# Softmax scaling in the attention head loop: one VectorE instruction becomes half VectorE, half ScalarE

## The chip, the cores and the metric

One Trainium2 chip, all 8 cores, each with 2 of the 16 samples and the same program. No core talks to another. The metric is device microseconds of the slowest core.

## The reference, cut to what matters

Per sample (2048 x 2048, f32): a gated feed-forward block, an attention block with 16 query heads and 4 key/value heads of 128 columns, and the feed-forward block again, each added to its input. The part that the change touches is the softmax in the attention block:

```python
logits = jnp.einsum('btkgh,bskh->bkgts', q * scale, k)
probs = jax.nn.softmax(logits.astype(jnp.float32), axis=-1).astype(logits.dtype)
encoded = jnp.einsum('bkgts,bskh->btkgh', probs, v)
encoded = encoded.reshape(B, T, N * H)
return jnp.dot(encoded, out_kernel)
```

with B = 2 samples a core, T = 2048, N = 16 heads, H = 128.

## The kernel before

`build_nc` emits one program. `ffn` (first block, x to xs1), `attn` (xs1 to xs2) and `ffn` (xs2 to y) follow each other with a barrier between. Every instruction goes through `b.op(engine, emit, reads, writes)`: it keeps for each key (such as `("xnbf", 0)`) the last writer and the readers since, and lets an instruction wait for the last writer of each key it reads, and for the last writer and the readers of each key it writes. A key stands for a whole buffer slot; two instructions that write different columns of one slot still wait for each other. Each engine runs its instructions in the order in which the program emits them.

`attn` handles a sample in three passes over 16 tiles of 128 rows. The first projects q and k (`a_proj`, L818, L824), normalises and rotates them (`rms_rope`) and writes q, transposed, to `qrope` in memory. The second projects v. The third, the head loop, loads a tile of q (`c2_load`), walks through the 16 heads, then multiplies the joined heads by the output weights (L995, 64 matmuls of 512 columns), adds the residual (L1002) and stores the tile through the ScalarE DMA queue.

One head has three parts:

- `c2_stage1(it, h)`: scores of 128 queries against 2048 keys in four matmuls (L884) into two PSUM tiles `pD0`, `pD1`; for each tile one exponential on ScalarE (L889, 1024 columns, a pointer operand as bias) into `probs[:, h % 2]` as bf16, with the row sum into `sacc`.
- `c2_stage2(it, h)`: on VectorE the two sums are added (`sums`, L899), inverted (`rsum`, L908), and the 2048 columns of `probs` multiplied by `rsum` into `xnbf[:, h % 2]` (L911); on TensorE 16 transposes of `xnbf` into the PSUM tile `pB` (L916); on VectorE two copies of 1024 columns from `pB` to `probsT` (L921, L925).
- `c2_stage2b(it, h)`: 16 accumulating matmuls with v (L934) and a copy into `encT` (L939).

They are emitted with heads one and two behind:

```python
for h in range(NH):
    c2_stage1(it, h)
    if h > 0:
        c2_stage2(it, h - 1)
    if h > 1:
        c2_stage2b(it, h - 2)
```

Of the kernel before, what the change touches and what calls it, by code (L numbers as in the profile page):

```python
# [11 lines left out]
AF = mybir.ActivationFunctionType  # L12
# [110 lines left out]
def build_nc(cfg):  # L123
    S, T, D, HF, HD = cfg["S"], cfg["T"], cfg["D"], cfg["HF"], cfg["HD"]
# [46 lines left out]
    with ExitStack() as st:  # L171
        b = B(nc, st)
# [9 lines left out]
        def PD(c):  # L182
# [10 lines left out]
            reads=[("ident",)], writes=[("ident",)])  # L193
# [13 lines left out]
        xnbf = sb("xnbf", [128, 2, max(D, CB)], BF16)  # L207
# [434 lines left out]
        def attn(src, src_name, dst, dst_name):  # L642
            with ExitStack() as sc:
# [3 lines left out]
                with ExitStack() as st_init:  # L647
# [11 lines left out]
                         writes=[("trow",)])  # L659
# [3 lines left out]
                         writes=[("irow",)])  # L663
                    b.op("vector", lambda e: e.tensor_single_scalar(rtmp[:, :], irow[:, :],
                                                                    64.0, ALU.is_ge),
                         reads=[("irow",)], writes=[("rtmp",)])
                    b.op("vector", lambda e: e.scalar_tensor_tensor(irow[:, :], rtmp[:, :], -64.0,
                                                                    irow[:, :], ALU.mult, ALU.add),
                         reads=[("rtmp",), ("irow",)], writes=[("irow",)])
                    b.op("vector", lambda e: e.tensor_scalar(rtmp[:, :], irow[:, :],  # L670
                                                             -LN1E4_LO / 64.0, None, ALU.mult),
                         reads=[("irow",)], writes=[("rtmp",)])
# [3 lines left out]
                         reads=[("irow",), ("rtmp",)], writes=[("irow",)])  # L676
                    b.op("scalar", lambda e: e.activation(irow[:, :], irow[:, :], AF.Exp),  # L677
                         reads=[("irow",)], writes=[("irow",)])
                    nstages = max(1, int(math.ceil(math.log2(max(2.0, T / TWO_PI)))))
                    for i in range(TT):  # L680
# [3 lines left out]
                            reads=[("trow",), ("irow",)], writes=[("pD0",)])  # L684
                        b.op("vector", lambda e: e.tensor_copy(wr1[:, :], pD0[:, 0:128]),
                             reads=[("pD0",)], writes=[("wr1",)])
                        b.op("vector", lambda e: e.memset(wr2[:, :], 0.0), writes=[("wr2",)])
                        for j in range(nstages - 1, -1, -1):
# [3 lines left out]
                                reads=[("wr1",)], writes=[("wr3",)])  # L692
                            b.op("vector", lambda e, cj=cj: e.scalar_tensor_tensor(
                                wr1[:, :], wr3[:, :], -cj, wr1[:, :], ALU.mult, ALU.add),
                                reads=[("wr3",), ("wr1",)], writes=[("wr1",)])
# [3 lines left out]
                                reads=[("wr3",), ("wr2",)], writes=[("wr2",)])  # L699
                        b.op("vector", lambda e: e.scalar_tensor_tensor(  # L700
                            wr1[:, :], wr2[:, :], -TWO_PI_LO, wr1[:, :], ALU.mult, ALU.add),
                            reads=[("wr2",), ("wr1",)], writes=[("wr1",)])
                        b.op("vector", lambda e: e.tensor_single_scalar(
                            wr3[:, :], wr1[:, :], PI_F, ALU.is_ge),
                            reads=[("wr1",)], writes=[("wr3",)])
                        b.op("vector", lambda e: e.scalar_tensor_tensor(
                            wr0[:, :], wr3[:, :], -TWO_PI_HI, wr1[:, :], ALU.mult, ALU.add),
                            reads=[("wr3",), ("wr1",)], writes=[("wr0",)])
                        b.op("scalar", lambda e, i=i: e.activation(
                            sinTM[:, i * 128:(i + 1) * 128], wr0[:, :], AF.Sin),  # L710
                            reads=[("wr0",)], writes=[("sinTM",)])
# [3 lines left out]
                            reads=[("sinTM",)], writes=[("sinTM",)])  # L715
                        b.op("vector", lambda e: e.tensor_scalar(
                            wr0[:, :], wr1[:, :], 1.0, PI_F / 2.0, ALU.mult, ALU.add),
                            reads=[("wr1",)], writes=[("wr0",)])
                        b.op("vector", lambda e: e.tensor_single_scalar(
                            wr3[:, :], wr0[:, :], PI_F, ALU.is_ge),  # L720
                            reads=[("wr0",)], writes=[("wr3",)])
                        b.op("vector", lambda e: e.scalar_tensor_tensor(
                            wr0[:, :], wr3[:, :], -TWO_PI_HI, wr0[:, :], ALU.mult, ALU.add),
                            reads=[("wr3",), ("wr0",)], writes=[("wr0",)])
                        b.op("scalar", lambda e, i=i: e.activation(
                            cosTM[:, i * 128:(i + 1) * 128], wr0[:, :], AF.Sin),
                            reads=[("wr0",)], writes=[("cosTM",)])
# [9 lines left out]
                rsum = sbl("rsum", [128, NH])  # L737
                probs = sbl("probs", [128, 2, max(T, D)], BF16)
# [156 lines left out]
                def c2_stage2(it, h):  # L895
                    kv = h // G
                    ps_ = h % 2
                    if NKB == 2:
                        b.op("vector", lambda e, h=h: e.tensor_tensor(  # L899
                            sums[:, h:h + 1], sacc[:, h % 2, 0:1], sacc[:, h % 2, 1:2],  # L900
                            ALU.add),
                            reads=[("sacc", h % 2, 0), ("sacc", h % 2, 1)],
                            writes=[("sums", h)])
                    else:
                        b.op("vector", lambda e, h=h: e.tensor_copy(
                            sums[:, h:h + 1], sacc[:, h % 2, 0:1]),
                            reads=[("sacc", h % 2, 0)], writes=[("sums", h)])
                    b.op("vector", lambda e, h=h: e.reciprocal(  # L908
                        rsum[:, h:h + 1], sums[:, h:h + 1]),
                        reads=[("sums", h)], writes=[("rsum", h)])  # L910
                    b.op("vector", lambda e, h=h, ps_=ps_: e.tensor_scalar(  # L911
                        xnbf[:, ps_, 0:T], probs[:, ps_, 0:T],
                        rsum[:, h:h + 1], None, ALU.mult),
                        reads=[("probs", ps_), ("rsum", h)], writes=[("xnbf", ps_)])
                    for c in range(TT):
                        b.op("tensor", lambda e, c=c, ps_=ps_: e.transpose(  # L916
                            pB[:, c * 128:(c + 1) * 128],
                            xnbf[:, ps_, c * 128:(c + 1) * 128], ident[:, :]),
                            reads=[("xnbf", ps_), ("ident",)], writes=[("pB",)])
                    half = T // 2  # L920
                    b.op("vector", lambda e, half=half, ps_=ps_: e.tensor_copy(  # L921
                        probsT[:, ps_, :, :].rearrange("p a b -> p (a b)")[:, 0:half],
                        pB[:, 0:half]),
                        reads=[("pB",)], writes=[("probsT", ps_)])
                    b.op("vector", lambda e, half=half, ps_=ps_: e.tensor_copy(  # L925
                        probsT[:, ps_, :, :].rearrange("p a b -> p (a b)")[:, half:T],
                        pB[:, half:T]),
                        reads=[("pB",)], writes=[("probsT", ps_)])
# [16 lines left out]
                for s in range(S):  # L945
# [11 lines left out]
                    for it in range(TT):  # L957
# [3 lines left out]
                        for kt in range(KT):  # L961
# [3 lines left out]
                                reads=[("xfm", slot), ("kvt",)], writes=[pvk])  # L965
                        if it + 1 < TT:
# [3 lines left out]
                            reads=[pvk], writes=[("v_tm", it)])  # L970
# [4 lines left out]
                    for it in range(TT):  # L975
# [4 lines left out]
                              reads=[(src_name, s, it)], writes=[tkey])  # L980
                        if it + 1 < TT:
                            c2_load(it + 1)
# [6 lines that stand above are left out]
                        c2_stage2(it, NH - 1)  # L989
                        c2_stage2b(it, NH - 2)  # L990
                        c2_stage2b(it, NH - 1)
                        for c in range(DC):
                            p, off, pk = PD(c)
                            for kt in range(NH):
# [4 lines left out]
                                    reads=[("wbig",)] + enc_reads, writes=[pk])  # L999
                        for c in range(DC):  # L1000
# [4 lines left out]
                                reads=[pk, tkey], writes=[("u1",)])  # L1005
                        b.dma("scalar", dst[s, it * 128:(it + 1) * 128, :], u1[:, 0:D],
                              reads=[("u1",)], writes=[(dst_name, s, it)])
# [34 lines left out]
```

How the kernel before makes its waits and increments, by code:

```python
    def _wait(self, eng, tok):  # L44
        if tok is None:
            return
        sem, val = tok
        d = self.waited[eng]
        k = id(sem)
        if d.get(k, 0) >= val:
            return
        getattr(self.nc, eng).wait_ge(sem, val)
        d[k] = val
# [25 lines left out]
    def op(self, eng, emit, reads=(), writes=()):  # L79
        skip = eng == "tensor"
        self._dep_waits(eng, reads, writes, skip_same=skip)
        inst = emit(getattr(self.nc, eng))
        self.cnt[eng] += 1
        inst.then_inc(self.sem[eng], 1)
        tok = (self.sem[eng], self.cnt[eng])
        self._record(tok, reads, writes)
        return tok
# [1 line left out]
    def dma(self, q, dst, src, reads=(), writes=()):  # L89
        Q = self.dmaq[q]
        i = Q["i"]
        Q["i"] = (i + 1) % len(Q["sems"])
        sem = Q["sems"][i]
        if Q["tot"][i]:
            self._wait(q, (sem, Q["tot"][i]))
        self._dep_waits(q, reads, writes)
        inst = getattr(self.nc, q).dma_start(dst, src)
        Q["tot"][i] += 16
        inst.then_inc(sem, 16)
        tok = (sem, Q["tot"][i])
        self._record(tok, reads, writes)
        return tok
```

## Time and profile before

| | us |
|---|---|
| median of 2 timed runs (10688.32 to 10749.89) | 10719.1 |
| the profiled execution's own time | 10503.69 |
| its span on the slowest core | 10502.1 |
| spans of the 8 cores | 10437.6 to 10502.1 |
| TensorE busy, of the span | 5479.3 (52%) |
| VectorE busy | 3481.2 (33%) |
| ScalarE busy | 2693.2 (26%) |

A row of the page or of an answer is read thus: PE is TensorE, PEld its weight loads, DVE is VectorE, ACT is ScalarE. `out<-in` are the program's names, `xN` a count. A busy engine is not one at its peak; idle time of an engine costs nothing unless the engine is on the chain that ends last. The granted clock (PEclk) is the share of TensorE's full clock that the chip gave in a stretch; 1.00 stands for 2.4 GHz and 0.50 for 1.2 GHz.

### The profile page before, as it was taken

The page shows a single profiled execution, that of the slowest core. Times are in us where ns is not written, and L with a number is a line of the kernel's source. Part 1 is how long each engine was busy: PE and PEld are TensorE (multiplying, and loading weights), DVE is VectorE, ACT ScalarE, POOL GpSimd, SP SyncE. Part 2 cuts the span into 40 slices and gives each one's busy share as a digit, 9 for nine tenths or more (in the row PEclk, how much of TensorE's full clock was granted, in tenths as well). Part 3 has the DMA queues.
Part 4 walks back from the last instruction along what each step waited for, and adds up shares of the span by engine and source line. Part 5 has one row for each costly group of instructions (what it writes and reads, how often), then busy time and mean ns, then how long its engine had stood idle before and what let it go on. Part 6 is the DMA issues. An engine that isn't in the chain of part 4 may idle for free.

```text
span 10502.1 us, 108015 instructions; the slowest of 8 cores (10437.6 to 10502.1 us)
## 1 busy us (share of the span) xinstructions
PE 5479.3 (52%) x35888; PEld 2744.1 (26%) x35888; DVE 3481.2 (33%) x6968; ACT 2693.2 (26%) x4732; POOL 179.2 (2%) x292
## 2 busy tenths in 40 slices
PE   2245666650004446777674455777764667676500
PEld 0111222220002223444442222444442222222100
DVE  1001011026663334454542334444443011110266
ACT  0011211212202222444441222444441211121222
POOL 0000000000000000000000000000000000000000
PEclk8677888875556768999996677999997888788755
DMA  8898545553311013000003004000004555455533
GB/s 144 151 204 215 187 167 199 189 140 146 139 47 47 35 47 95 29 31 31 31 19 82 33 35 108 31 31 31 27 25 101 184 194 190 161 209 181 142 145 135
DMA packets 211408, 1139.73 MB, mean 109 GB/s; under 512 B 18340, under 2 KB 92068, under 8 KB 137124
## 3 DMA queue, kind: packets, MB, share of 16 engines
q1 hardware_dynamic: 53000, 486.60, 12.8%
q10 hardware_dynamic: 48384, 453.01, 11.5%
q0 software_dynamic: 109472, 193.22, 11.3%
q8 instruction: 291, 4.77, 0.2%
q14 instruction: 261, 2.14, 0.1%
HBM read 1074.27 MB, written 218.10 MB: 123 GB/s over the span
## 4 chain that ended last, share of the span: by engine, by line
PE 38%; DVE 24%; DMA 15%; issue 9%; ACT 8%; another core or an unknown queue 3%; ACTq 1%; DVEq 1%; POOL 0%; POOLq 0%; SPq 0%
PE pC L392 7%; PE pB L916 6%; PE pD L818 5%; PE pD L501 5%; PE pD L552 5%; PE pD L995 4%; DVE xnbf L911 4%; DVE probsT_at L921 3%; DVE st L229 3%; ACT encT_at L749 3%; DMA win_y<-d2bf 2%; DMA win_xs<-d2w 2%; DMA win_y<-d1bf 2%; DMA win_xs<-d2bf 2%
## 5 line engine op out<-in xcount | busy, mean ns | idle before, releaser
L889 ACT ACTIVATE probs_at<-pD,cq_at 128x1024 bf16<-128x1024 f32 x1024 | 1140.5, 1114 | 1590.1 <-PE pD L884 770.4
L392 PE MATMUL pC<-wbig,xfm 128*128 128x512 bf16 x4096 | 969.3, 392 | 29.5 <-DVE xfm L254 29.5
L916 PE MATMUL pB<-ident,xnbf 128*128 128x128 bf16 x8192 | 579.9, 227 | 695.5 <-DVE xnbf L911 695.4
L254 DVE COPY xfm<-pB 128x2048 bf16<-128x2048 bf16 x128 | 156.8, 1225 | 1874.6 <-PE pB L247 1874.6
L916 PEld LDWEIGHTS pB<-ident,xnbf 128*128 128x128 bf16 x8192 | 501.0, 102 | 945.2 <-issue 945.2
L884 PE MATMUL pD<-k_fm_at,xfm 128*128 128x512 bf16 x2048 | 578.0, 402 | 96.5 <-ACT probs_at L889 54.5
L921 DVE COPY probsT_at<-pB 128x1024 bf16<-128x1024 bf16 x512 | 354.2, 692 | 711.0 <-PE pC L934 644.9
L934 PE MATMUL pC<-probsT_at,v_tm_at 128*128 128x128 bf16 x8192 | 566.7, 225 | 20.7 <-DVE probsT_at L925 20.3
L818 PE MATMUL pD<-wbig,xfm 128*128 128x512 bf16 x2048 | 528.7, 426 | 92.6 <-DMA wbig<-qk 92.6
L501 PE MATMUL pD<-win_xs,tfm_xs 128*2 128x512 bf16 x1024 | 319.6, 482 | 455.6 <-DMA win_xs<-d1w 283.7
L392 PEld LDWEIGHTS pC<-wbig,xfm 128*128 128x128 bf16 x4096 | 390.0, 100 | 552.2 <-issue 152.2
L934 PEld LDWEIGHTS pC<-probsT_at,v_tm_at 128*128 128x128 bf16 x8192 | 503.0, 101 | 26.1 <-issue 26.1
L240 DVE TENSOR_SCALAR nmr<-mu,rr 128x1 f32<-128x1 f32 x192 | 41.1, 214 | 1280.4 <-ACT rr L220 1280.4
L995 PE MATMUL pD<-wbig,encT_at 128*128 128x512 bf16 x2048 | 448.8, 380 | 21.3 <-DVE encT_at L939 21.3
L229 DVE BATCH_NORM_STATS2 st<-xt 128x6 f32<-128x512 f32 x512 | 354.6, 693 | 277.2 <-DMA xt<-xs 147.3
L749 ACT ACTIVATE encT_at<-probs_at 128x128 bf16<-128x128 bf16 x640 | 197.9, 309 | 954.9 <-DVE probs_at L833 592.3
L552 PE MATMUL pD<-win_xs,t2fm_xs 128*2 128x512 bf16 x1024 | 307.2, 468 | 244.0 <-DMA win_xs<-d2bf 128.9
L398 ACT ACTIVATE usig_xs<-pC 128x512 bf16<-128x512 f32 x128 | 76.5, 597 | 1388.5 <-PE pC L312 1257.8
L501 PE MATMUL pD<-win_y,tfm_y 128*2 128x512 bf16 x1024 | 307.1, 467 | 222.9 <-DMA win_y<-d1bf 220.3
L217 ACT ACTIVATE n<-n 128x1 f32<-128x1 f32 (+1 forms) x268 | 54.1, 202 | 1368.2 <-DVE n L214 1285.9
L911 DVE TENSOR_SCALAR xnbf<-probs_at,rsum_at 128x2048 bf16<-128x2048 bf16 x512 | 385.7, 753 | 57.4 <-DVE rsum_at L908 3.8
L681 PE MATMUL pD<-irow,trow 1*128 1x128 f32 x32 | 12.2, 482 | 736.3 <-ACT irow L677 584.7
(202 smaller groups left out, 6401.6 us busy)
## 6 DMA issues: line engine op xcount, KB each, us to landing
xt<-xs SPq DMA_DIRECT2D x160, 1024.0 KB, 7.9
xt<-x SPq DMA_DIRECT2D x64, 1024.0 KB, 9.7
xs<-u ACTq DMA_DIRECT2D x64, 1024.0 KB, 4.4
win_y<-d1bf SPq DMA_DIRECT2D x32, 2048.0 KB, 8.4
win_y<-d1bf ACTq DMA_DIRECT2D x32, 2048.0 KB, 9.2
win_y<-d2bf SPq DMA_DIRECT2D x32, 2048.0 KB, 8.8
win_y<-d2bf ACTq DMA_DIRECT2D x32, 2048.0 KB, 9.0
win_xs<-d1bf SPq DMA_DIRECT2D x24, 2048.0 KB, 8.8
```

The lines of the kernel that those rows point to most:

```text
L229: b.op("vector", lambda e, c=c: e.bn_stats(st6[0:rows, sl, c, :], src_ap[:, c * chunk:(c + 1) * chunk]), reads=[src_key], writes=[("st6", ...
L392: b.op("tensor", lambda e, c=c, kt=kt, p=p, fsl=fsl: e.matmul(p[:, 0:512], xfm[:, fsl, kt, :], wbig[:, kt, c * 512:(c + 1) * 512], start=( ...
L501: b.op("tensor", lambda e, kt=kt, slot=slot, p=p, off=off: e.matmul(p[0:2, off:off + 512], tfm[:, kt, :], win[:, slot, kt, :], start=(kt = ...
L552: b.op("tensor", lambda e, kt=kt, g=g, cc=cc, slot2=slot2, p=p, off=off: e.matmul(p[0:2, off:off + 512], t2fm[:, kt, :], win[:, slot2, g * ...
L818: b.op("tensor", lambda e, c=c, kt=kt, p=p, off=off, slot=slot: e.matmul(p[:, off:off + 512], xfm[:, slot, kt, :], wbig[:, kt, c * 512:(c ...
L884: b.op("tensor", lambda e, h=h, kb=kb, c=c, kv=kv, p=p, kch=kch, slot=slot: e.matmul(p[:, c * kch:(c + 1) * kch], xfm[:, slot, h, :], k_fm ...
L889: b.op("scalar", lambda e, it=it, h=h, kb=kb, p=p, ps_=ps_: e.activation(probs[:, ps_, kb * KB:(kb + 1) * KB], p[:, 0:KB], AF.Exp, bias=cq ...
L911: b.op("vector", lambda e, h=h, ps_=ps_: e.tensor_scalar(xnbf[:, ps_, 0:T], probs[:, ps_, 0:T], rsum[:, h:h + 1], None, ALU.mult), reads=[ ...
L916: b.op("tensor", lambda e, c=c, ps_=ps_: e.transpose(pB[:, c * 128:(c + 1) * 128], xnbf[:, ps_, c * 128:(c + 1) * 128], ident[:, :]), read ...
L921: b.op("vector", lambda e, half=half, ps_=ps_: e.tensor_copy(probsT[:, ps_, :, :].rearrange("p a b -> p (a b)")[:, 0:half], pB[:, 0:half]) ...
L934: b.op("tensor", lambda e, kt=kt, kv=kv, pv=pv, ps_=ps_: e.matmul(pv[:, 0:128], v_tm[:, kt, kv * 128:(kv + 1) * 128], probsT[:, ps_, kt, : ...
L995: b.op("tensor", lambda e, c=c, kt=kt, p=p, off=off: e.matmul(p[:, off:off + 512], encT[:, kt, :], wbig[:, kt, c * 512:(c + 1) * 512], sta ...
```

## The change

The multiplication of `probs` by `rsum` (L911) is cut at column 1024. VectorE does the first half as before. The second half is a ScalarE activation, Identity with `rsum` as its per-partition scale, which reads and writes the same keys. The other instructions and their order stay.

```diff
                     b.op("vector", lambda e, h=h, ps_=ps_: e.tensor_scalar(
-                        xnbf[:, ps_, 0:T], probs[:, ps_, 0:T],
+                        xnbf[:, ps_, 0:T // 2], probs[:, ps_, 0:T // 2],
                         rsum[:, h:h + 1], None, ALU.mult),
+                        reads=[("probs", ps_), ("rsum", h)], writes=[("xnbf", ps_)])
+                    b.op("scalar", lambda e, h=h, ps_=ps_: e.activation(
+                        xnbf[:, ps_, T // 2:T], probs[:, ps_, T // 2:T],
+                        AF.Identity, scale=rsum[:, h:h + 1]),
                         reads=[("probs", ps_), ("rsum", h)], writes=[("xnbf", ps_)])
```

## Rows read from the trace of the kernel before

**Rows 1.** The page's head and part 1: span; each engine's busy us, share, instructions.

```profile
span 10502.1 us, 108015 instructions; the slowest of 8 cores (10437.6 to 10502.1 us)
...
PE 5479.3 (52%) x35888; PEld 2744.1 (26%) x35888; DVE 3481.2 (33%) x6968; ACT 2693.2 (26%) x4732; POOL 179.2 (2%) x292
```

**Rows 2.** Groups of the first sample's head loop, 4105 to 5495 us: busy, mean ns, idle before.

```profile
L889 ACT ACTIVATE probs_at<-pD,cq_at 128x1024 bf16<-128x1024 f32 x504 | 561.4, 1114 | 788.1 <-PE pD L884 373.3 <-DVE u L1002 363.5 <-DVE sums_at L899 24.5
L916 PE MATMUL pB<-ident,xnbf 128*128 128x128 bf16 x4015 | 284.9, 228 | 340.2 <-DVE xnbf L911 340.2
```

**Rows 3.** The chain of waits from 5008 to 5070 us, shares by line.

```profile
by line: PE pB L916 24.9%; issue 20.4%; DVE xnbf L911 17.3%; DVE probsT_at L921 16.6%; DVE encT_at L939 6.3%; DVE rsum_at L908 4.0%; PE pC L934 3.9%; DVE probsT_at L925 2.5%; DVEq L52 2.4%; DVE sums_at L899 1.8%
```

**Rows 4.** Timeline of one head: start us, length us, engine, operation, idle before.

```profile
5010.20 1.11 ACT L889 ACTIVATE probs_at<-pD,cq_at 128x1024 bf16<-128x1024 f32 x1 [1.95 <-PE pD L884]
...
5010.68 0.16 DVE L908 RECIPROCAL rsum_at<-sums_at 128x1 f32<-128x1 f32 x1
5010.95 0.75 DVE L911 TENSOR_SCALAR xnbf<-probs_at,rsum_at 128x2048 bf16<-128x2048 bf16 x1
...
5011.50 1.11 ACT L889 ACTIVATE probs_at<-pD,cq_at 128x1024 bf16<-128x1024 f32 x1
...
5011.85 1.05 PE L916 MATMUL pB<-ident,xnbf 128*128 128x128 bf16 x16 [1.37 <-DVE xnbf L911]
5012.51 0.19 ACT L889 ACTIVATION_READ_ACCUMULATOR probs_at<-pD,cq_at 128x1 f32 x1
...
5012.74 1.06 PE L934 MATMUL pC<-probsT_at,v_tm_at 128*128 128x128 bf16 x16
5013.01 0.69 DVE L921 COPY probsT_at<-pB 128x1024 bf16<-128x1024 bf16 x1 [1.31 <-PE pC L934]
...
5013.64 1.03 PE L884 MATMUL pD<-k_fm_at,xfm 128*128 128x512 bf16 x4
5013.81 0.69 DVE L925 COPY probsT_at<-pB 128x1024 bf16<-128x1024 bf16 x1
5014.38 1.12 ACT L889 ACTIVATE probs_at<-pD,cq_at 128x1024 bf16<-128x1024 f32 x1 [1.68 <-PE pD L884]
```

**Rows 5.** Timeline: the output projections of two tiles in a row, as far as shown.

```profile
4982.69 13.97 PE L995 MATMUL pD<-wbig,encT_at 128*128 128x512 bf16 x64 [0.74 <-DVE encT_at L939]
...
5071.08 2.10 PE L995 MATMUL pD<-wbig,encT_at 128*128 128x512 bf16 x9 [0.65 <-DVE encT_at L939]
```

**Rows 6.** Groups elsewhere, as in rows 2: scaling on DVE, activations and table loads on ACT.

```profile
L911 DVE TENSOR_SCALAR xnbf<-probs_at,rsum_at 128x2048 bf16<-128x2048 bf16 x512 | 385.7, 753 | 57.4 <-DVE rsum_at L908 3.8
L780 DVE TENSOR_SCALAR xnbf<-probsT_at,rr 128x512 bf16<-128x512 bf16 x16 | 5.7, 353 | 2.8 <-DVE probsT_at L777 2.8
L806 ACT ACTIVATE xnbf<-xt,nmr,rr 128x2048 bf16<-128x2048 f32 x24 | 50.2, 2093 | 22.4 <-PE pD L818 10.2 <-PE pC L962 6.1 <-issue 5.4
L408 ACT ACTIVATE usig_y<-usig_y 128x2048 bf16<-128x2048 bf16 x16 | 30.5, 1909 | 1.5
L520 ACT ACT_TABLE_LOAD x10 | 12.8, 1283 | 17.2 <-PE pD L506 17.1
```

**Rows 7.** Timeline at a tile's start, where the granted clock is low.

```profile
5002.87 1.87 PE L916 MATMUL pB<-ident,xnbf 128*128 128x128 bf16 x16 [0.38 <-DVE xnbf L911]
...
5004.53 1.91 PE L884 MATMUL pD<-k_fm_at,xfm 128*128 128x512 bf16 x4
...
5005.74 1.12 ACT L889 ACTIVATE probs_at<-pD,cq_at 128x1024 bf16<-128x1024 f32 x1 [1.90 <-PE pD L884]
```

**Rows 8.** Busy us by stretch (head loop, tile's start, q/k projection), then granted clock, DMA share.

```profile
4922.00:4972.00 50.00, 34.02 (x435) 25.46 (x434) 30.48 (x72) 28.94 (x48) 0.00 (x0) 1.00 0.01 1
4999.00:5007.00 8.00, 5.52 (x25) 2.41 (x24) 2.92 (x8) 5.75 (x10) 0.00 (x0) 0.58 0.32 131
5500.00:5700.00 200.00, 75.03 (x471) 40.77 (x468) 51.53 (x106) 33.07 (x113) 2.28 (x2) 0.69 0.42 95
5800.00:6000.00 200.00, 101.02 (x502) 49.20 (x500) 69.25 (x143) 49.18 (x199) 0.00 (x0) 0.72 0.10 36
```

## The prediction, made before the changed kernel was run

> **What bounds the kernel now.** I read the page first: the profiled execution's span is 10502.1 us, and no engine is busy for much more than half of it [rows 1]. So no engine's total sets the time, and a stage has to be read by its waits. The change sits in the head loop of the attention stage. The groups of that stage, for the first of its two samples, come next [rows 2]: PE sat idle for 340.2 us in front of the transposes of L916, and DVE's `xnbf` (L911, the line that is changed) ended all of it. ACT, which gets new work, is idle for 788 us there; that is why the change looks affordable, and it is the number to distrust. The chain of waits for 62 us of pure head loop [rows 3] has transposes, `xnbf`, the `probsT` copies and the small DVE operations in it; L889, the exponentials, is not among the lines it lists. Today a head is a loop between PE and DVE: 16 transposes, two PSUM copies, `encT` copy, `sums`, `rsum`, scaling, the next head's transposes.
>
> The timeline of one head shows the order that decides [rows 4]. From one head's first exponential (5010.20) to the next head's (5014.38) is 4.18 us. Within it the scaling of the head before runs on DVE at 5010.95 for 0.75 us and the transposes start at 5011.85, 0.15 us after its end. But ACT is in the middle of *this* head's exponentials then: the second starts at 5011.50, and its accumulator read ends at 5012.51 + 0.19 = 5012.70. ACT's idle time lies behind that point, until the next scores arrive at 5014.38. It is not free when the scaling is due.
>
> A tile of 128 query rows has 16 heads, then the output projection; from one projection's start (4982.69) to the next one's (5071.08) is 88.4 us, and there are 32 tiles [rows 5].
>
> **The change, part by part.** *DVE's half.* The same operation took 353 ns for 512 columns and 753 ns for 2048 [rows 6]; the straight line between them gives 0.49 us for 1024, 0.27 us less per head.
>
> *ACT's half*, new, 512 instructions. No row has this form. The nearest is the exponential of L889, 1024 columns to bf16 with one pointer operand, 1114 ns [rows 2]. Half of the 2048-column activation of L408 gives 0.955 us; half of the Identity of L806, which takes a per-partition scale as the new one does, gives 1.05 us [rows 6]. I take 1.11, since halving leaves the fixed part out, and keep 0.955 for the range. So ACT's half alone costs more than DVE's whole did (0.75 us): even side by side it would be no gain.
>
> The Trainium skill, "ScalarE: Activation LUTs", section "Rules for kernel authors", says to multiply on VectorE, not ScalarE, being up to about three times faster in bf16; the trace agrees, 753 ns against 2093 ns for 2048 columns [rows 6]. From the same page's section "What ACT_TABLE_LOAD costs" (186 ns, 93 ns for one pointer operand, 0.833 ns a column) an estimate is 1132 ns, and the sum would be about 9 us longer by it.
>
> *Where it stands in the queue.* `c2_stage1(it, h)` is issued before `c2_stage2(it, h-1)`, so ACT's order becomes exponential, exponential (head h), scale (head h-1). Both halves also carry the key `("xnbf", ps_)` as a write, so the ACT half waits for DVE's; that is no price here, for DVE's half would end near 5010.95 + 0.49 = 5011.44, before ACT is free at 5012.70. Behind the new instruction on ACT stand only the next head's exponentials (and, once a tile, the output store); these wait for PE, and PE waits for the new instruction. PE takes its work in order too: scores of h, transposes of h-1, `encT` products of h-2, scores of h+1. So a new loop closes: exponentials, ACT half, transposes, products, scores, exponentials. DVE's copies run beside products and exponentials and fall off the path: the 0.27 us saved there is worth nothing. No DMA is moved.
>
> *One head at the full clock* [rows 4]: from the first exponential to the end of the second one's read 2.50 us; 0.10 us to the next instruction, as between the two exponentials; ACT half 1.11; 0.15 to PE, as now from DVE. The transposes thus start 3.86 us after the first exponential (now 1.65). From them the next exponential follows as now: 0.89 to the products, 0.90 to the scores, 0.74 to the exponential, 2.53 us. Sum 6.39, against 4.18: **+2.2 us**.
>
> *One head at half clock.* PE would work 2.8 us and wait 3.6 us per head. The granted clock is 1.00 in a stretch of head loop now, and 0.58 in the 8 us at a tile's start, where PE waited for copies and exponentials [rows 8]. There, 16 transposes take 1.87 us instead of 1.05, the scores behind them start 1.66 us after their start, not 0.89, and the exponential 1.21 us after the scores' start, not 0.74 [rows 7]. With the products like the transposes: 3.86 + 1.66 + 1.66 + 1.21 = 8.39 us, **+4.2 us**.
>
> *Which of the two.* The stage that projects q and k has PE busy for 0.38 to 0.51 of the time in bursts with waits between, and a granted clock of 0.69 to 0.72 [rows 8]; the new loop, 2.8 busy in 6.4 us, resembles that. At 0.70 the chip is at 1.2 GHz for 0.6 of the time and at 2.4 GHz for 0.4. If x of the heads run at half clock, 8.4x/(8.4x + 6.4(1-x)) = 0.6, so x = 0.53 and the mean head is 7.46 us, **+3.28 us**.
>
> The Trainium skill, "TensorE: Matmul & The Clock Gate", section "HAM oscillation — how this bites in real kernels", describes bursts with waits between whose clock falls in every round; by it alone every head would begin at half clock, which goes from the mean head towards the 8.39 us of the half clock; no run yet shows it for this loop.
>
> *A tile.* 15 heads' transposes stand behind a later head's exponentials: 15 x 3.28 = 49.2 us. The last head's has none behind it; there DVE half, hop, ACT half (0.49 + 0.10 + 1.11) replace 0.75: +0.95. The last transposes and two groups of products each cost 0.77 us more at half clock, for 0.53 of the cases: +1.2. The projection, 13.97 us, would begin at low clock after these waits; if for the 7 us or so that the low stretch lasts now at a tile's start, +3.5. Sum 54.9 us, times 32 tiles: **+1757 us**, or 10503.7 + 1757 = 12261 us on the profiled execution's own time. The median of the timed runs, 10719.1, lies 215 us above that execution; on that footing it is **12476, predicted 12480 us**.
>
> **The rivals.** *Full clock kept* (7%): 15 x 2.2 + 0.95 = 34 us a tile, +1090 us, 11590 (11810 on the median). For it: the 1.00 in the head loop now. Against it: PE's wait per head grows from 1.4 to 3.6 us.
>
> *Half clock throughout* (5%): 15 x 4.2 + 0.95 + 2.3 + 14 = 80 us a tile, +2570, 13070 (13290). Against it: transposes, products and scores make one unbroken block of over 5 us at half clock, and at the tile's start the clock was back within 8 us [rows 8].
>
> *Not slower* (3%): the halves run side by side. ACT would have to be free when `rsum` is ready, at 5010.9, so the exponentials would have to end 1.8 us sooner than they do [rows 4]; from there on `xnbf` is complete 1.11 us after `rsum` rather than 0.75, and the price is 0.36 x 512 = 184 us, 10690 (10900): +1.7%. With 0.955 us and the 0.27 saved on DVE it could come out even. Against it: the order of issue, and that ACT's row shows no gap there.
>
> *Table loads* (2%): if Identity and the exponential could not share ACT's table, two loads of 1283 ns [rows 6] would join each head: 2 x 1.283 x 512 = +1310 on top, 13570 (13790). Against it: Identity of L806 runs between logarithms and exponentials in this stage, and the loads that I saw stand around the Gelu of the feed-forward.
>
> **How the numbers follow.** My case has 83%. Its own spread: ACT half at 0.955 us, -80 us; a third of the heads at half clock rather than 0.53, -190; four fifths, +260; the profiled footing rather than the median, -215. That gives 12000 to 12750; I put 12000 to 12800, which leaves out the rivals, 17%, and little else. About 2% is what a measurement of this kernel can tell from no change. All cases but the third are slower by far more: slower 0.97; the third splits into same 0.02 and faster 0.01.
>
> **What would show it.** In the profile after: PE's idle time before the transposes is ended by ACT's `xnbf`, not DVE's, and is about twice as long; DVE's scaling means about 0.49 us and ACT's about 1.1; a head takes 6.4 or 8.4 us, rarely 4.2; in the chain of waits of a head loop L889 enters and the `probsT` copies leave; the granted clock of the head loop is near 0.7. If the clock stays at 1.00, my term for it is wrong and the time falls to about 11700; if PE's idle time is still ended by DVE, the queue argument is wrong altogether.

## The result, and the profile after

The changed kernel takes 12355.9 us (median of 11 runs, 12315.6 to 12466.6); the kernel before, measured beside it, 10637.9 us (10 runs). The ratio is 1.172, with a 95% interval of 1.165 to 1.179: slower by 17%. The ratio compares undisturbed runs alone: five of the ten of the kernel before lie within 1.5% of its fastest (10478 to 10625 us, mean 10555), while the other five, and the two behind the forecast's 10719 us with them, are slower. The forecast was 12480 us, 12000 to 12800. The profiled executions differ by 12344.1 - 10502.1 = 1842 us of span, where the sum had 1757.

First the page of the changed kernel: its head, and busy us of each engine with its share of the span. Beside [rows 1] no engine is busier in share, but for PE's weight loads (28% against 26%); the time is waiting, and PE's own work has become longer (6335 us against 5479) for the same 35888 matmuls.

```profile
span 12344.1 us, 109614 instructions; the slowest of 8 cores (12272.8 to 12344.1 us)
...
PE 6335.4 (51%) x35888; PEld 3422.8 (28%) x35888; DVE 3384.6 (27%) x6968; ACT 3225.4 (26%) x5244; POOL 178.5 (1%) x292
```

The groups of both samples' head loops (4090 to 9800 us), busy us, mean ns, and the idle time of the engine in front of them with what ended it. They answer [rows 2, 6].

```profile
L920 PE MATMUL pB<-ident,xnbf 128*128 128x128 bf16 x8192 | 864.3, 289 | 1708.5 <-ACT xnbf L915 1708.5
L915 ACT ACTIVATE xnbf<-probs_at,rsum_at 128x1024 bf16<-128x1024 bf16 x512 | 581.9, 1136 | 157.5 <-DVE xnbf L911 157.5
L911 DVE TENSOR_SCALAR xnbf<-probs_at,rsum_at 128x1024 bf16<-128x1024 bf16 x512 | 249.1, 486 | 57.4 <-DVE rsum_at L908 3.8
```

PE's idle time in front of the transposes, 340.2 us for the first sample's 251 heads seen before [rows 2], is 1708.5 us for 512 heads: 1.36 us a head became 3.34. It is ended by ACT's `xnbf` alone. One transpose went from 228 to 289 ns in the mean, the mark of a lower clock. ACT's half takes 1.136 us, DVE's 0.486. ACT's wait for DVE's half, 157.5 us, lies whole in the last head of each tile (4.92 us each), where no exponentials stand ahead; in the other 15 heads ACT does not wait for it.

The chain of waits over 62 us of head loop, shares by line, answers [rows 3]: the exponentials (L889) and ACT's half (L915) have come in, the `probsT` copies have gone, and the products (L938, 3.9% before) and the scores (L884) count now.

```profile
by line: issue 24.9%; PE pC L938 20.0%; PE pB L920 18.8%; ACT xnbf L915 13.5%; ACT probs_at L889 12.9%; PE pD L884 9.6%; ACTq L52 0.9%
```

The timeline of one head of the changed kernel, which answers [rows 4]: start us, length us, engine, operation, idle before.

```profile
5001.00 1.11 ACT L889 ACTIVATE probs_at<-pD,cq_at 128x1024 bf16<-128x1024 f32 x1 [4.28 <-PE pD L884]
5001.25 0.49 DVE L911 TENSOR_SCALAR xnbf<-probs_at,rsum_at 128x1024 bf16<-128x1024 bf16 x1
...
5002.30 1.11 ACT L889 ACTIVATE probs_at<-pD,cq_at 128x1024 bf16<-128x1024 f32 x1
5003.31 0.19 ACT L889 ACTIVATION_READ_ACCUMULATOR probs_at<-pD,cq_at 128x1 f32 x1
5003.40 1.14 ACT L915 ACTIVATE xnbf<-probs_at,rsum_at 128x1024 bf16<-128x1024 bf16 x1
...
5004.90 1.86 PE L920 MATMUL pB<-ident,xnbf 128*128 128x128 bf16 x16 [3.62 <-ACT xnbf L915]
...
5006.55 1.91 PE L938 MATMUL pC<-probsT_at,v_tm_at 128*128 128x128 bf16 x16
...
5008.26 1.91 PE L884 MATMUL pD<-k_fm_at,xfm 128*128 128x512 bf16 x4
...
5009.47 1.11 ACT L889 ACTIVATE probs_at<-pD,cq_at 128x1024 bf16<-128x1024 f32 x1 [4.93 <-PE pD L884]
```

DVE's half is done at 5001.74; ACT reaches its half only at 5003.40, behind both exponentials. This head takes 9.47 - 1.00 = 8.47 us, and PE stands still until ACT is through. From one output projection's start to the next one's is now 147.1 us, against 88.4 in [rows 5]:

```profile
4959.56 13.97 PE L999 MATMUL pD<-wbig,encT_at 128*128 128x512 bf16 x64 [0.54 <-DVE encT_at L943]
...
5106.68 0.59 PE L999 MATMUL pD<-wbig,encT_at 128*128 128x512 bf16 x2 [0.54 <-DVE encT_at L943]
```

Over all tiles the median of that distance is 146.8 us after and 89.1 before; 57.7 x 32 = 1846 us is the whole difference of the spans. The stretches ahead of, between and behind the two samples' head loops differ by 14 us at most, and by -4 us in sum.

### The profile page after: what moved, and what is told of

Its sections match the earlier page's. It is cut to its first block, busy times and chain, and to the rows that moved or that the text cites. A ratio compares the mean times of both kernels' runs of the same rounds, so it can differ in the third digit from the quotient of the medians.

```text
span 12344.1 us, 109614 instructions; the slowest of 8 cores (12272.8 to 12344.1 us)
## 1 busy us (share of the span) xinstructions
PE 6335.4 (51%) x35888; PEld 3422.8 (28%) x35888; DVE 3384.6 (27%) x6968; ACT 3225.4 (26%) x5244; POOL 178.5 (1%) x292
## 4 chain that ended last, share of the span: by engine, by line
PE 43%; ACT 15%; DMA 13%; DVE 13%; issue 11%; another core or an unknown queue 3%; ACTq 1%; DVEq 0%; POOL 0%; POOLq 0%; SPq 0%
PE pB L920 7%; PE pC L938 7%; PE pC L392 6%; ACT xnbf L915 4%; PE pD L818 4%; ACT probs_at L889 4%; PE pD L501 4%; PE pD L552 4%; PE pD L999 4%; PE pD L884 3%; DVE st L229 2%; ACT encT_at L749 2%; DMA win_y<-d2bf 2%; DMA win_xs<-d2w 2%
## 5 line engine op out<-in xcount | busy, mean ns | idle before, releaser
L889 ACT ACTIVATE probs_at<-pD,cq_at 128x1024 bf16<-128x1024 f32 x1024 | 1139.5, 1113 | 2751.7 <-PE pD L884 2703.4
L920 PE MATMUL pB<-ident,xnbf 128*128 128x128 bf16 x8192 | 864.3, 289 | 1708.5 <-ACT xnbf L915 1708.5
L920 PEld LDWEIGHTS pB<-ident,xnbf 128*128 128x128 bf16 x8192 | 745.2, 132 | 2039.9 <-issue 2039.9
L938 PE MATMUL pC<-probsT_at,v_tm_at 128*128 128x128 bf16 x8192 | 953.3, 308 | 2.4 <-DVE probsT_at L929 1.5
L938 PEld LDWEIGHTS pC<-probsT_at,v_tm_at 128*128 128x128 bf16 x8192 | 874.5, 147 | 9.9 <-issue 9.9
L884 PE MATMUL pD<-k_fm_at,xfm 128*128 128x512 bf16 x2048 | 792.1, 522 | 101.4 <-ACT probs_at L889 59.3
L915 ACT ACTIVATE xnbf<-probs_at,rsum_at 128x1024 bf16<-128x1024 bf16 x512 | 581.9, 1136 | 157.5 <-DVE xnbf L911 157.5
L398 ACT ACTIVATE usig_y<-pC 128x512 bf16<-128x512 f32 x128 | 76.4, 597 | 1237.0 <-PE pC L312 1236.9
```

Of the source, the lines that this page charges most:

```text
L884: b.op("tensor", lambda e, h=h, kb=kb, c=c, kv=kv, p=p, kch=kch, slot=slot: e.matmul(p[:, c * kch:(c + 1) * kch], xfm[:, slot, h, :], k_fm ...
L889: b.op("scalar", lambda e, it=it, h=h, kb=kb, p=p, ps_=ps_: e.activation(probs[:, ps_, kb * KB:(kb + 1) * KB], p[:, 0:KB], AF.Exp, bias=cq ...
L915: b.op("scalar", lambda e, h=h, ps_=ps_: e.activation(xnbf[:, ps_, T // 2:T], probs[:, ps_, T // 2:T], AF.Identity, scale=rsum[:, h:h + 1] ...
L920: b.op("tensor", lambda e, c=c, ps_=ps_: e.transpose(pB[:, c * 128:(c + 1) * 128], xnbf[:, ps_, c * 128:(c + 1) * 128], ident[:, :]), read ...
L938: b.op("tensor", lambda e, kt=kt, kv=kv, pv=pv, ps_=ps_: e.matmul(pv[:, 0:128], v_tm[:, kt, kv * 128:(kv + 1) * 128], probsT[:, ps_, kt, : ...
```

## Experiments

In what follows a head is the time from its first exponential to the next head's; its mean is over heads 4 to 14 of all 32 tiles of the slowest core, worked out from the starts of L889. It is 4.16 us before and 8.14 us after.

**Theory:** the ScalarE half waits in its in-order queue behind the next head's exponentials, so PE and ACT work in turns; PE's longer waits then bring its clock down, which makes its part longer too. **Rivals:** ScalarE is simply the slower multiplier, and the half waits for VectorE's half because of the shared key, wherever it stands; and the clock is a sign of the waits, not a price.

### ScalarE's share cut to two columns

```diff
-xnbf[:, ps_, 0:T // 2], probs[:, ps_, 0:T // 2],
+xnbf[:, ps_, 0:T - 2], probs[:, ps_, 0:T - 2],
-xnbf[:, ps_, T // 2:T], probs[:, ps_, T // 2:T],
+xnbf[:, ps_, T - 2:T], probs[:, ps_, T - 2:T],
```

> The changed kernel's order and waits, but ScalarE's share is 2 columns and VectorE's 2046. Theory (place in the queue): the transposes still wait for both exponentials of the next head; at the full clock a head is 2.50 + 0.10 + 0.2 + 0.15 + 2.53 = 5.5 us in place of 4.18, +1.3 x 15 x 32 = +630 us, about 11140; with the clock falling in part of the heads up to about 11800. Rival (ScalarE's length is the price): a short instruction costs some 0.3 us a head, about 10650.

Measured: 11686 us. The timeline of one head:

```profile
5054.82 0.19 ACT L889 ACTIVATION_READ_ACCUMULATOR probs_at<-pD,cq_at 128x1 f32 x1
5054.92 0.29 ACT L915 ACTIVATE xnbf<-probs_at,rsum_at 128x2 bf16<-128x2 bf16 x1
...
5055.56 1.86 PE L920 MATMUL pB<-ident,xnbf 128*128 128x128 bf16 x16 [2.78 <-ACT xnbf L915]
```

An instruction of 0.29 us on two columns costs 1180 us over the profiled execution before (one run), two thirds of the change's loss: PE waits 2.78 us for it, because it stands behind the exponentials. Heads take 5.58 us at the least (5.5 was expected) and 6.73 in the mean. ScalarE's speed as a multiplier explains the remaining third at most. The rival's 10650 us is out.

### The scaling emitted ahead of the exponentials

The part of `c2_stage2` up to the ScalarE half becomes `c2_scale`:

```diff
+                            if h > 0:
+                                c2_scale(it, h - 1)
                             c2_stage1(it, h)
                             if h > 0:
                                 c2_stage2(it, h - 1)
...
+                        c2_scale(it, NH - 1)
                         c2_stage2(it, NH - 1)
```

> The two halves of the scaling, with their sums and reciprocal, are emitted ahead of the next head's scores and exponentials; nothing else is moved, and the transposes stay where they are in TensorE's order. Theory (place in ScalarE's queue): the ScalarE half no longer stands behind two exponentials, so it costs only its own length in series with VectorE's half, 0.49 + 0.10 + 1.14 in place of 0.75 us, about +0.95 us a head, x 512 = +490 us on 10504: about 10990, heads of about 5.1 us, granted clock of the head loop near 1.00. Rival (ScalarE's slower multiplication and the wait between the halves are the price, wherever they stand): as the changed kernel, about 12340.

Measured: 11416 us (the profiled execution; a second run took 11509). From its timeline, a head at the full clock:

```profile
5004.28 0.49 DVE L911 TENSOR_SCALAR xnbf<-probs_at,rsum_at 128x1024 bf16<-128x1024 bf16 x1
...
5004.86 1.15 ACT L915 ACTIVATE xnbf<-probs_at,rsum_at 128x1024 bf16<-128x1024 bf16 x1 [1.83 <-DVE xnbf L911]
5005.92 1.10 ACT L889 ACTIVATE probs_at<-pD,cq_at 128x1024 bf16<-128x1024 f32 x1
...
5006.37 1.05 PE L922 MATMUL pB<-ident,xnbf 128*128 128x128 bf16 x16 [1.32 <-ACT xnbf L915]
...
5011.29 1.10 ACT L889 ACTIVATE probs_at<-pD,cq_at 128x1024 bf16<-128x1024 f32 x1
```

ACT's half now waits for DVE's alone. The time goes the way of the theory, 940 us under the changed kernel, so the rival's price wherever the halves stand is out; but it misses its 10990 by more than 400. Heads take 5.37 us where the clock is full (5.1 expected), and 5.85 in the mean, since the clock still falls. What is behind the 0.2 us too much follows with the order of waits, below.

### The same, with the halves independent

```diff
-                        reads=[("probs", ps_), ("rsum", h)], writes=[("xnbf", ps_)])
+                        reads=[("probs", ps_), ("rsum", h)], writes=[("xnbf2", ps_)])
...
-                            reads=[("xnbf", ps_), ("ident",)], writes=[("pB",)])
+                            reads=[("xnbf", ps_), ("xnbf2", ps_), ("ident",)], writes=[("pB",)])
```

> As the run before, and the ScalarE half has a key of its own, so that it doesn't wait for VectorE's half; the transposes wait for both. Theory: the halves run side by side, xnbf is complete about 1.14 us after rsum in place of 0.75, +0.36 to +0.40 us a head, x 512 = +184 to +205 us: about 10700, ratio 1.017 to 1.020. This is the best that this split can do. Rival (a split that truly runs in parallel is a gain): below 10504, heads under 4.18 us.

Measured: 10738 us, ratio 1.019 (1.003 to 1.035). Two rows of its timeline; the halves start 0.01 us apart:

```profile
5061.00 1.15 ACT L915 ACTIVATE xnbf<-probs_at,rsum_at 128x1024 bf16<-128x1024 bf16 x1 [2.15 <-DVE rsum_at L908]
5061.01 0.49 DVE L911 TENSOR_SCALAR xnbf<-probs_at,rsum_at 128x1024 bf16<-128x1024 bf16 x1
```

A head takes 4.56 us, 0.38 more than the usual 4.18, as 1.15 - 0.75 = 0.40 us says, and nearly every head takes the same. So with a cut at the middle the best is a small loss: ScalarE's half alone is longer than VectorE's whole. A smaller share for ScalarE beside VectorE's was not run. As an estimate, straight lines through 0.29 us for 2 columns and 1.14 for 1024 on ACT, and 0.49 for 1024 and 0.75 for 2048 on DVE, meet near 430 columns for ACT, with about 0.64 us on both, 0.11 less than DVE's whole.

Together with the experiment before, this one also shows that the shared key does cost time, once the queue place is mended: a head at the full clock is 4.56 us here and 5.16 in the series of both edits below. At the changed kernel's place it could not, as DVE's half is done 1.66 us before ACT's begins there.

### The order of the waits in front of the transposes

In the changed kernel the first transpose starts 5004.90 - (5003.40 + 1.14) = 0.36 us after the ScalarE half's end; the median over all 512 heads is 0.36 too. With the halves independent, and in [rows 4] after DVE's scaling, it is 0.15. The transposes wait for what they read, then for what they write. With `xnbf` last written by ScalarE, the wait for ScalarE comes first and one for VectorE, for the copies out of `pB`, stands behind it; before, one VectorE wait did for both. Naming `rsum` first turns the two round:

```diff
-                            reads=[("xnbf", ps_), ("ident",)], writes=[("pB",)])
+                            reads=[("rsum", h), ("xnbf", ps_), ("ident",)], writes=[("pB",)])
```

> The changed kernel; the transposes name rsum as their first read, so that TensorE first waits for VectorE (long done by then, and late enough to cover the copies out of pB as well) and last for ScalarE. In the changed kernel the ScalarE wait comes first and a VectorE wait for the copies stands behind it. Theory (the second wait, though already met, delays the transposes: from the end of ScalarE's half to the first transpose 0.36 us in the changed kernel, 0.15 in the run with own keys): 0.21 us a head less, x 512 = -108 us, about 12240. Rival (the 0.36 us is TensorE starting slowly after a long idle time): as the changed kernel, 12350, the gap still 0.36.

Measured: 12273 us, ratio 1.162 (1.153 to 1.171), against the changed kernel's 1.172 (1.165 to 1.179). All four of its runs (12206 to 12301 us) lie under the changed kernel's, but the intervals of the ratio overlap, so the whole time alone does not settle it. The timeline does:

```profile
5043.59 1.14 ACT L915 ACTIVATE xnbf<-probs_at,rsum_at 128x1024 bf16<-128x1024 bf16 x1
...
5044.87 1.87 PE L920 MATMUL pB<-ident,xnbf 128*128 128x128 bf16 x16 [3.40 <-ACT xnbf L915]
```

5044.87 - (5043.59 + 1.14) = 0.14 us after a wait of 3.40 us, and 0.14 to 0.15 in nearly every head: the long idle time is not what made the start slow. A head falls by 0.28 us to 7.86, and the tile from 146.8 to 142.5 us; 4.3 x 32 = 138 us in the head loops, against 108 expected. The medians of the whole time differ by 82 us.

The miss of the first reordering was then put to the test with both edits together:

> The first experiment (scaling emitted ahead of the next head's exponentials, halves in series), with the wait order of the fifth (rsum first, ScalarE last). The first one came out at 11415 where 10990 was expected: 5.37 us a head at the full clock and 5.85 in the mean. Theory (its miss is the trailing wait, 0.21 us, and the clock, which falls in part of the heads): 5.16 us a head at the full clock; 11300 if the clock falls as before, down to about 11000 if the shorter wait of TensorE keeps it up. Rival (the miss is something else in the series of the two halves): still 5.37 us a head at the full clock, about 11400.

Measured: 11332.5 us (one run). The shortest usual head is 5.16 us, as expected, so the series of the two halves holds nothing else of size; the mean is 5.49, since the clock went on falling. The trailing wait was 0.21 us of the miss, the clock the rest.

### TensorE kept at work while it waits

```diff
+                    for c in range(48):
+                        b.op("tensor", lambda e, c=c: e.transpose(
+                            pB[:, (c % TT) * 128:(c % TT + 1) * 128],
+                            ident[:, :], ident[:, :]),
+                            reads=[("ident",)], writes=[("pB",)])
                     for c in range(TT):
```

> The changed kernel with 48 extra transposes of the identity into pB ahead of each head's own transposes, which fill TensorE's wait with work whose result is overwritten. Theory (about 2.2 us of the 3.8 us that a head lost is the new loop, the rest the clock at 1.2 GHz): the granted clock of the head loop rises from 0.73 to near 1.00, 48 transposes take 2.7 us of the 3.6 us wait, and a head falls to about 6.4 us: about 11600. Rival (the clock is only a sign of the wait, not a price): no gain, 12340 or more.

Measured: 11461 us (one run), 895 under the changed kernel with 24576 more transposes. Over heads 4 to 14 the granted clock is 1.00. The timeline of one head:

```profile
5001.71 1.11 ACT L889 ACTIVATE probs_at<-pD,cq_at 128x1024 bf16<-128x1024 f32 x1 [2.67 <-PE pD L884]
...
5001.98 2.84 PE L920 MATMUL pB<-ident 128*128 128x128 bf16 x48
...
5004.12 1.14 ACT L915 ACTIVATE xnbf<-probs_at,rsum_at 128x1024 bf16<-128x1024 bf16 x1
5005.40 1.05 PE L925 MATMUL pB<-ident,xnbf 128*128 128x128 bf16 x16 [0.58 <-ACT xnbf L915]
5006.29 1.06 PE L943 MATMUL pC<-probsT_at,v_tm_at 128*128 128x128 bf16 x16
...
5007.93 1.11 ACT L889 ACTIVATE probs_at<-pD,cq_at 128x1024 bf16<-128x1024 f32 x1 [2.67 <-PE pD L884]
```

The 16 transposes are back at 1.05 us and a head takes 6.22 us. Here the extra transposes take over the VectorE wait for `pB`, so 0.14 us follows ACT's end; with the trailing wait's 0.21 us (5.37 - 5.16 above) a head at the full clock would be 6.43 us. So of the changed kernel's 8.14 us, 8.14 - 6.43 = 1.71 us is the clock, and of the whole loss per head, 8.14 - 4.16 = 3.98, the new loop is 2.27. The clock is a price, not only a sign.

In the page's slices of the changed kernel's head loop the granted clock is about 0.7. By stretch, its rows show where it is low: busy us of PE, PEld, DVE, ACT, POOL, then the granted clock, first for 62 us of head loop, then in turn for a wait, the block of work behind it, and so on.

```profile
5000.00:5062.00 62.00, 34.86 (x263) 25.82 (x260) 18.28 (x47) 27.55 (x40) 0.00 (x0) 0.72 0.00 1
...
5001.30:5004.80 3.50, 0.00 (x0) 0.00 (x0) 0.44 (x1) 3.14 (x5) 0.00 (x0) 0.81 0.00 0
5004.90:5010.10 5.20, 5.20 (x36) 3.80 (x36) 2.39 (x6) 0.63 (x1) 0.00 (x0) 0.50 0.01 3
5010.20:5013.30 3.10, 0.00 (x0) 0.00 (x0) 0.00 (x0) 2.71 (x5) 0.00 (x0) 0.99 0.00 0
5013.40:5017.80 4.40, 4.40 (x36) 3.47 (x36) 2.18 (x6) 0.27 (x1) 0.00 (x0) 0.61 0.00 0
5017.90:5021.40 3.50, 0.00 (x0) 0.00 (x0) 0.11 (x1) 3.08 (x5) 0.00 (x0) 0.87 0.00 0
5021.40:5026.60 5.20, 5.17 (x36) 3.85 (x36) 2.39 (x6) 0.59 (x1) 0.00 (x0) 0.50 0.00 0
```

While PE works the clock is 0.50 to 0.61; while it waits, 0.81 to 0.99. Over heads 4 to 14 of all tiles it is 0.57 while PE works and 0.90 while it waits: the full clock is granted mostly behind a block of work, and is spent on waiting. The Trainium skill, "TensorE: Matmul & The Clock Gate", section "HAM oscillation — how this bites in real kernels", has bursts between waits that begin at the low clock every time. This trace agrees in part: the clock is low when the transposes start in 209 of these 352 heads, and falls within the block in most of the others, as in the second block above (0.61); only in 12 do all 16 transposes run at the full clock.

### Work for ScalarE where it is free

The kernel before, scaling whole on VectorE; the second copy out of `pB` goes to ScalarE, under a key of its own, which the products (L934) read too:

```diff
-                    b.op("vector", lambda e, half=half, ps_=ps_: e.tensor_copy(
+                    b.op("scalar", lambda e, half=half, ps_=ps_: e.activation(
                         probsT[:, ps_, :, :].rearrange("p a b -> p (a b)")[:, half:T],
-                        pB[:, half:T]),
-                        reads=[("pB",)], writes=[("probsT", ps_)])
+                        pB[:, half:T], AF.Identity),
+                        reads=[("pB",)], writes=[("probsT2", ps_)])
```

> The kernel before, with the scaling whole on VectorE, and the second copy out of pB (1024 columns, L925) on ScalarE under a key of its own. In emission order it stands behind the exponentials of the next head, in the gap in which ScalarE waits for the scores after that. Theory (ScalarE's idle time is usable at this place and not where the scaling needs it): ScalarE copies from about 1.2 us after the transposes' start for 1.1 us and is done before the next exponential, due 2.53 us after it; the loop through VectorE is 0.8 us shorter but the products bound it earlier, so a head goes from 4.18 to 3.65 to 3.75 us, -0.45 x 15 x 32 = -210 us, ratio about 0.98. Rival (any work added to ScalarE in the head loop lengthens it): not faster, 10500 or more.

Measured: 10286 us, ratio 0.978 (0.971 to 0.986): faster than both kernels, though the interval leaves open whether by 2%. A usual head takes 3.80 us (3.65 to 3.75 expected). From the timeline of core 0, one round of its loop:

```profile
5012.75 0.75 DVE L911 TENSOR_SCALAR xnbf<-probs_at,rsum_at 128x2048 bf16<-128x2048 bf16 x1
...
5013.76 1.05 PE L916 MATMUL pB<-ident,xnbf 128*128 128x128 bf16 x16 [0.98 <-ACT probs_at L889]
...
5014.65 1.06 PE L934 MATMUL pC<-probsT_at,v_tm_at 128*128 128x128 bf16 x16
...
5014.91 1.02 ACT L925 ACTIVATE probsT_at<-pB 128x1024 bf16<-128x1024 bf16 x1
5014.92 0.69 DVE L921 COPY probsT_at<-pB 128x1024 bf16<-128x1024 bf16 x1 [1.41 <-PE pC L934]
5015.81 0.29 DVE L939 CAST encT_at<-pC 128x128 bf16<-128x128 f32 x1 [0.20 <-PE pC L934]
...
5016.54 0.75 DVE L911 TENSOR_SCALAR xnbf<-probs_at,rsum_at 128x2048 bf16<-128x2048 bf16 x1
...
5017.56 1.05 PE L916 MATMUL pB<-ident,xnbf 128*128 128x128 bf16 x16 [1.85 <-DVE xnbf L911]
```

The two copies run side by side, the `encT` copy now waits for the products and no longer for a second copy, and the loop goes transposes, products, `encT`, scaling, transposes: 5017.56 - 5013.76 = 3.80 us. The first transposes' row names ACT's exponential as what ended the wait, but both rounds start 0.26 to 0.27 us after the scaling's end (5013.50 and 5017.29), so it is the scaling. Before it was 0.15 us; here a wait for ACT, for its copy out of `pB`, stands behind the one for the scaling, which fits the trailing wait above and the 0.05 us and more over the expected head, though no run parts it. Almost the same piece of work for ScalarE, 1.02 us a head, wins 0.38 us a head here and loses 3.98 there.

## Why the prediction held, point by point

*The queue.* Right, and the cause: ACT's half stands behind both exponentials, PE's idle time before the transposes is ended by ACT and is more than twice as long, and a two-column instruction at that place costs two thirds of the loss.

*No price for the shared key at that place.* Right in the sense of the sum: DVE's half ended 1.66 us before ACT's began.

*ACT's half.* 1.11 us forecast, 1.136 measured; the estimate from the Trainium skill, "ScalarE: Activation LUTs", section "What ACT_TABLE_LOAD costs", 1132 ns, was closer.

*First exponential to transposes.* 3.86 us forecast, 3.90 in the head shown, but by two errors that cancel. ACT's half starts 2.40 us after the first exponential, not 2.60, as it does not wait for the end of the accumulator read; and the step to PE takes 0.36, not 0.15 "as now from DVE", because a second wait stands behind the first. I had not looked at which waits the transposes would have.

*A head at half clock.* 8.39 forecast; the head shown has 8.47.

*The share of the half clock.* This was the term that was mis-sized. The mean granted clock was foreseen well (0.70; the rows of the head loop have it near 0.7), but turning it into a share x of heads assumed that the clock is as low in waits as in work. It is not: the low clock falls on the work. The clock's part of a head was put at 7.46 - 6.39 = 1.07 us and is 1.71; with 8.47 for a slow and 6.43 for a fast head, x is (8.14 - 6.43)/(8.47 - 6.43) = 0.84, not 0.53. The range had four fifths as its bound, and just misses that share. And x is a weight, not a count of heads: the forecast had heads of 6.4 or 8.4 us, but the shortest of heads 4 to 14 takes 7.63 us and none runs through at the full clock.

*A tile.* The head loop from the first head's exponential to the last one's grew by 52.7 us, and from there to the projection by 5.0: 57.7, of 54.9 forecast. The 15 x 3.28 us with 0.95 and 1.2 behind them made 51.4, so these were short by 6.3 us; the projection's +3.5 was wrong, it takes 13.97 us as before.

*The footing.* On the profiled execution's own time 12261 was forecast, and that execution has 12345.7, 85 us more. On the median the forecast lies 124 us too high instead: of the kernel before, more runs put the median 134 us above its profiled execution, not 215, and the changed kernel's median is only 10 us above its own. So it is partly luck that the median was met to about 1%: the head loop was put 90 us too short (2.8 x 32), the footing over 200 us too high for the changed kernel.

*The rivals.* The clock was neither kept (heads would take 6.4 us) nor low throughout (heads of 7.63 us are among them, and the waits have 0.90). The parallel halves were built: 10738 us and 1.9% slower, where +1.7% had been worked out. Table loads did not come: ACT ran 5244 instructions after and 4732 before, and the 512 more are the halves themselves.

## What to carry to other kernels

An engine's idle share says nothing of whether it is free when the work is due: put the new instruction into its queue in the emission order and read what stands ahead of it, above all work that waits for the engine which will wait for the new instruction. Moving work to the slower engine pays only where the receiver is free when the work falls due, as for the copy out of `pB`. And where a new long wait of TensorE appears (3.34 us a head here), price its work near the low clock, not at the stretch's mean.

## What was not expected of the hardware

A wait that is already met still costs, if it stands behind the one that ends last: 0.36 us from ScalarE's end to the first transpose with it (the changed kernel), 0.14 without (the wait order turned round).

Small differences in a head decide about the clock. With heads of 4.56 us (the halves independent) the granted clock over heads 4 to 14 is 1.00 in the mean; with 5.16 us at the full clock (both edits) it is 0.81 to 0.85, by core, and the mean head takes 5.49 us.
